# Per-engine tables of waits at PSUM tiles that are left out

### Which function is being tuned?

```python
x = _layernorm(x + _L0_gnn_ref(x, adj, ...), axis=-1)
x = _layernorm(x + _L1_gnn_ref(x, adj, L1_gnn_W, L1_gnn_b), axis=-1)
x = _layernorm(x + _L2_gnn_ref(x, adj, ...), axis=-1)
x = _layernorm(x + _L3_gnn_ref(x, adj, L3_gnn_W, L3_gnn_b), axis=-1)
# L0: twice attn = softmax(where(adj > 0, leaky(f1 + f2), NEG_INF)); elu(attn @ Wh), then the feed-forward part
# L1, L3: deg * (mi + b) + adj @ mj
# L2: softmax of masked q @ k.T * scale, @ v, @ Wo.T + bo
```

### What does the change do?

Each wait at a PSUM tile now carries a name: what is waited for ("filled", "read" or "vacant"), "last " where it is the tile of batch b-1, and the tile. A wait whose name stands in the table IMPLIED of its engine is not issued. By the change's own description these are waits which another wait of the same engine has already. No computing instruction, no order and no place is changed. The other hunks only add `"last "` to the calls with `b - 1`, as the last hunk here does.

```diff
--- before.py
+++ after.py
@@ -36,6 +36,40 @@
 DEPTH = 4
 
 
+
+
+IMPLIED = {
+    mybir.EngineType.SP: frozenset((
+        "filled last f", "filled last wh00", "filled last wh01", "filled last wh10",
+    )),
+    mybir.EngineType.Pool: frozenset(),
+    mybir.EngineType.Activation: frozenset((
+        "filled last a", "filled last a3", "filled last av0", "filled last av1", "filled last av2",
+        "filled last av3", "filled last av_", "filled last e2_", "filled last e3", "filled last f",
+        "filled last k", "filled last m3_0", "filled last m3_1", "filled last o", "filled last o0",
+        "filled last o1", "filled last q", "filled last s3", "filled last s7", "filled last v",
+        "filled last w2_0", "filled last w2_1", "filled last wh00", "filled last wh01", "filled last wh10",
+        "filled last wh11", "filled last y", "filled t3_4", "filled wh00",
+    )),
+    mybir.EngineType.DVE: frozenset((
+        "filled e0", "filled e1", "filled e2", "filled last f2", "filled last o0", "filled last o1",
+        "filled last t1_2", "filled last t1_3", "filled last t2_", "filled last t3_5", "filled last t3_6",
+        "filled last t3_7", "filled last x2t", "filled last xt", "filled last y", "filled s3", "filled s5",
+        "filled s6", "filled s7", "filled t1_1", "filled t3_1", "read last m0", "read last m1", "read m0",
+        "read m1", "read m3_0", "read m3_1",
+    )),
+    mybir.EngineType.PE: frozenset((
+        "read k", "read m0", "read m3_0", "read o0", "read q", "read t1_0", "read t1_1", "read t3_0",
+        "read t3_1", "read t3_2", "read t3_3", "read t3_4", "read t3_5", "read t3_6", "read v", "read w2_0",
+        "read wh00", "read wh01", "read wh11", "read xt", "vacant a3", "vacant av0", "vacant av3", "vacant e0",
+        "vacant e1", "vacant e2", "vacant e2_", "vacant e3", "vacant f", "vacant f2", "vacant hid", "vacant k",
+        "vacant m3_0", "vacant q", "vacant s0", "vacant s1", "vacant s4", "vacant s5", "vacant t2_",
+        "vacant t3_5", "vacant t3_6", "vacant v", "vacant w2_1", "vacant wh01", "vacant wh10", "vacant wh11",
+        "vacant x2t", "vacant x3t", "vacant xt",
+    )),
+}
+
+
 class Banks:
 
 
@@ -64,24 +98,23 @@
             return sum(min(max(d, 0), self.n_batches) for d in done)
         return b * len(shifts) + (len(shifts) * shifts[i] - sum(shifts) + i + 1)
 
-    def filled(self, tile, b):
-        return self.full[self.place[tile][0]], self.count(tile, b)
-
-    def was_read(self, tile, b):
-        return self.read[self.place[tile][0]], self.count(tile, b)
+    def filled(self, tile, b, last=""):
+        return self.full[self.place[tile][0]], self.count(tile, b), f"filled {last}{tile}"
+
+    def was_read(self, tile, b, last=""):
+        return self.read[self.place[tile][0]], self.count(tile, b), f"read {last}{tile}"
 
     def vacant(self, tile, b):
         r, earlier = self.place[tile][0], self.count(tile, b) - 1
         if earlier == 0 and r == self.setup_bank:
 
             return self.setup_taken
-        return self.read[r], earlier
+        return self.read[r], earlier, "vacant " + tile
 
 
 def wait(eng, sem_value):
-
-    sem, value = sem_value
-    if value > 0:
+    sem, value, *bank = sem_value
+    if value > 0 and not (bank and bank[0] in IMPLIED[eng.engine]):
         eng.wait_ge(sem, value)
 
 
@@ -552,20 +585,20 @@
             def probs_t_1(b, h):
                 wait(act, banks.filled(f"t1_{h}", b))
 
-                wait(act, banks.filled(f"av{h - 2}", b) if h >= 2 else banks.filled(f"av{h + 2}", b - 1))
+                wait(act, banks.filled(f"av{h - 2}", b) if h >= 2 else banks.filled(f"av{h + 2}", b - 1, "last "))
                 nc.scalar.activation(pt1_h[:, h % 2], banks.half(f"t1_{h}"), ACT.Copy).then_inc(pt1_hi, 1)
 
             def probs_t_2(b):
                 wait(act, banks.filled("t2_", b))
 
-                wait(act, banks.filled("av_", b - 1))
-                wait(act, banks.filled("a", b - 1))
+                wait(act, banks.filled("av_", b - 1, "last "))
+                wait(act, banks.filled("a", b - 1, "last "))
                 nc.scalar.activation(pt2_h[:], banks.half("t2_"), ACT.Copy).then_inc(pt2_hi, 1)
 
             def probs_t_3(b, h):
                 wait(act, banks.filled(f"t3_{h}", b))
 
-                wait(act, banks.filled("o0", b) if h >= PT3 else banks.filled("o1" if h < HM - PT3 else "o0", b - 1))
+                wait(act, banks.filled("o0", b) if h >= PT3 else banks.filled("o1" if h < HM - PT3 else "o0", b - 1, "last "))
                 nc.scalar.activation(pt3[:, h % PT3], banks.half(f"t3_{h}"), ACT.Copy)\
                     .then_inc(banks.was_read(f"t3_{h}", b)[0], 1)
```

More of the change, by code:

```diff
@@ L294, in load_xt @@
                 for tile in ("wh00", "wh01", "wh10", "wh11", "f"):
-                    wait(sp, banks.filled(tile, b - 1))
+                    wait(sp, banks.filled(tile, b - 1, "last "))
                 sp.dma_start(xt_s[:], rows_of(xt, b)).then_inc(xt_loaded, 16)
@@ L387, in x2_const @@
                 pool.wait_ge(x2_ready, b + 1)
-                wait(pool, banks.was_read("o", b - 1))
+                wait(pool, banks.was_read("o", b - 1, "last "))
                 nc.gpsimd.tensor_tensor(x2b[:], x2[:], both(BO), ALU.add).then_inc(x2b_ready, 1)
@@ L481, in xt_upper @@
                 for tile in ("wh00", "wh01", "wh10", "wh11", "f"):
-                    wait(act, banks.filled(tile, b - 1))
+                    wait(act, banks.filled(tile, b - 1, "last "))
                 nc.scalar.activation(xt_h[:], xt_s[:], ACT.Copy).then_inc(xt_hi, 1)
@@ L488, in feats_copy @@
                 for h in (2 * half, 2 * half + 1):
-                    wait(act, banks.filled(f"av{h}", b - 1))
+                    wait(act, banks.filled(f"av{h}", b - 1, "last "))
                 nc.scalar.activation(feats_h[:, t, half * 512:(half + 1) * 512], banks.ap(tile)[:], ACT.Copy)\
@@ L583, in heads_upper @@
                 wait(act, banks.was_read(f"av{h}", b))
-                wait(act, banks.filled("w2_0", b - 1))
-                wait(act, banks.filled("w2_1", b - 1))
+                wait(act, banks.filled("w2_0", b - 1, "last "))
+                wait(act, banks.filled("w2_1", b - 1, "last "))
                 nc.scalar.activation(heads_h[:, 2 * h:2 * h + 2], elu1[:, h % 2], ACT.Copy).then_inc(heads_hi, 1)
@@ L590, in elu_relu_2 @@
                 wait(act, banks.filled("av_", b))
-                wait(act, banks.filled("y", b - 1))
+                wait(act, banks.filled("y", b - 1, "last "))
                 nc.scalar.activation(out2_t[:], banks.half("av_"), ACT.Relu, scale=-1.0).then_inc(elu2_relu, 1)
@@ L621, in qk_upper @@
                 for h in (3, 7):
-                    wait(act, banks.filled(f"s{h}", b - 1))
+                    wait(act, banks.filled(f"s{h}", b - 1, "last "))
                 for m in range(K):
@@ L628, in att_copy @@
                 wait(act, banks.filled(f"o{g}", b))
-                wait(act, banks.filled("o", b - 1))
+                wait(act, banks.filled("o", b - 1, "last "))
                 nc.scalar.activation(att_t[:, g], banks.ap(f"o{g}")[:, 0:N], ACT.Copy).then_inc(banks.was_read(f"o{g}", b)[0], 1)
@@ L651, in mj1_upper @@
                 wait(act, banks.filled("av_", b))
-                mj_upper(b, f"m{t}", t, mj1_h, banks.filled("a", b - 1), mj1_hi)
+                mj_upper(b, f"m{t}", t, mj1_h, banks.filled("a", b - 1, "last "), mj1_hi)
             def mj3_upper(b, t):
-                mj_upper(b, f"m3_{t}", t, mj3_h, banks.filled("a3", b - 1), mj3_hi)
+                mj_upper(b, f"m3_{t}", t, mj3_h, banks.filled("a3", b - 1, "last "), mj3_hi)
             def queries(b):
@@ L828, in feats2_lower @@
                 dve.wait_ge(feats2_hi, b * T + t + 1)
-                wait(dve, banks.filled("f2", b - 1))
+                wait(dve, banks.filled("f2", b - 1, "last "))
                 nc.vector.tensor_copy(coeff2[:, t].rearrange("p (c r) -> p c r", r=2),
@@ L865, in logits_1 @@
                 wait_all(banks.filled("e3", b), banks.filled(f"e{h}", b),
-                           banks.filled(f"t1_{h - 2}", b) if h >= 2 else banks.filled(f"t1_{h + 2}", b - 1))
+                           banks.filled(f"t1_{h - 2}", b) if h >= 2 else banks.filled(f"t1_{h + 2}", b - 1, "last "))
                 lowest(f"e{h}", b, p1[:, h % 2], gat_mask, low1[:, h % 2])
@@ L873, in logits_2 @@
             def logits_2(b):
-                wait_all(banks.filled("e2_", b), banks.filled("t2_", b - 1), banks.filled("y", b - 1))
+                wait_all(banks.filled("e2_", b), banks.filled("t2_", b - 1, "last "), banks.filled("y", b - 1, "last "))
                 lowest("e2_", b, p2, gat_mask, low2)
@@ L881, in logits_3 @@
             def logits_3(b, h):
-                before_h = banks.filled(f"t3_{h - R3}", b) if h >= R3 else banks.filled(f"t3_{6 + h if h < 2 else 5}", b - 1)
```

(11 more changed lines are left out.)

### Where does the old version spend its time?

One profiled execution on the slowest core, in us unless ns is written; L12 is line 12 of the kernel. 1 busy time (PEld: TensorE's weight loads), 2 busy tenths in 40 slices (PEclk: granted clock), 3 DMA queues, 4 the chain that ended last, 5 costly groups with the idle time before them and its releaser, 6 DMA issues.

```text
span 1716.8 us, 40642 instructions
## 1 busy us (share of the span) xinstructions
PE 1643.1 (96%) x13184; PEld 1443.2 (84%) x13184; DVE 1338.1 (78%) x4502; ACT 1372.1 (80%) x3755; POOL 1003.4 (58%) x937
## 2 busy tenths in 40 slices
PE   6779999999999999999999999999999999999985
PEld 5668898888889888889888888988888898888864
DVE  4467888877888887888888778888778888877774
ACT  4568888888888888888888888888888888888753
POOL 1356666556666555666655566665556665556642
PEclk9899999999999999999999999999999999999998
DMA  6000000000000000000000000000000000000000
GB/s 213 7 7 14 14 20 20 20 14 14 18 15 20 20 19 10 17 14 20 20 20 14 13 20 14 20 20 20 14 14 20 14 20 20 20 12 15 8 14 13
DMA packets 34366, 36.10 MB, mean 21 GB/s; under 512 B 2416, under 2 KB 33520, under 8 KB 34160
## 3 DMA queue, kind: packets, MB, share of 16 engines
q1 hardware_dynamic: 32416, 31.93, 6.1%
q10 hardware_dynamic: 1744, 1.58, 0.3%
HBM read 25.12 MB, written 8.39 MB: 20 GB/s over the span
## 4 chain that ended last, share of the span: by engine, by line
PE 79%; ACT 10%; DVE 4%; issue 4%; POOL 2%; DMA 1%; ACTq 0%; POOLq 0%; DVEq 0%
PE bank L1166 48%; PE bank L1183 12%; PE bank L1307 3%; PE bank L1343 3%; PE bank L1370 3%; PE bank L1288 3%; PE bank L1276 3%; DVE x L925 3%; ACT p L528 2%; ACT pt L569 2%; ACT g_key L510 2%; PE bank L1290 2%; ACT p L524 1%; ACT g_query L511 1%; ACT var_eps L476 1%
## 5 line engine op out<-in xcount | busy, mean ns | idle before, releaser
L342 POOL TENSOR_TENSOR p<-p,inv 128x512 f32<-128x512 f32 x416 | 443.7, 1067 | 361.2 <-DVE inv L890 361.0
L528 ACT ACTIVATE p<-p,nmax 128x256 f32<-128x256 f32 x832 | 414.0, 501 | 68.4 <-DVE nmax L856 60.2
L1183 PE MATMUL bank<-ident_s,p 128*128 128x128 f32 x1664 | 251.5, 277 | 9.0 <-POOL p L342 5.3
L1183 PEld LDWEIGHTS bank<-ident_s,p 128*128 128x128 f32 x1664 | 194.1, 142 | 41.9 <-POOL p L342 22.5
L856 DVE CUSTOM_DVE_ANT_0 p<-bank,att_mask 128x256 f32<-128x256 f32 x512 | 192.5, 417 | 22.6 <-PE bank L1183 15.6
L925 DVE TENSOR_SCALAR x<-x,mean_var,rstd 128x256 f32<-128x256 f32 x320 | 186.2, 624 | 25.4 <-POOL rstd L357 23.6
L357 POOL TENSOR_TENSOR rstd<-var_eps,minus_half 128x2 f32<-128x2 f32 x160 | 112.0, 700 | 150.1 <-ACT var_eps L476 150.1
L376 POOL TENSOR_TENSOR heads_l<-elu,heads_h 128x512 fp32r<-128x512 f32 x128 | 167.6, 1311 | 18.1 <-ACT heads_h L587 13.8
L856 DVE CUSTOM_DVE_ANT_0 p<-bank,gat_mask 128x256 f32<-128x256 f32 x320 | 122.3, 419 | 70.5 <-PE bank L1209 39.4
L1166 PE MATMUL bank<-pt_h,feats_h 128*128 128x256 f32 x512 | 153.0, 299 | 5.9 <-DVE pt_l L838 5.9
L528 ACT ACTIVATION_READ_ACCUMULATOR p<-p,nmax 128x1 f32 x832 | 158.5, 190 | 0.0
(11 more groups left out here) (167 smaller groups left out, 5302.1 us busy)
## 6 DMA issues: line engine op xcount, KB each, us to landing
xt_l_given<-in_xt_dram SPq DMA_DIRECT2D x32, 256.0 KB, 2.7
x_s<-in_x_dram SPq DMA_DIRECT2D x32, 256.0 KB, 2.7
out_dram<-x SPq DMA_DIRECT2D x32, 256.0 KB, 2.2
wout_l_given<-in_w_out_dram SPq DMA_DIRECT2D x2, 512.0 KB, 8.7
l_l_given<-in_l_wt_dram SPq DMA_DIRECT2D x4, 256.0 KB, 8.1
rows<-in_row_vectors_dram SPq DMA_DIRECT2D x1, 640.0 KB, 9.1
wh_l_given<-in_w_heads_dram ACTq DMA_DIRECT2D x2, 256.0 KB, 4.4
wh_l_given<-in_w_heads_dram SPq DMA_DIRECT2D x2, 256.0 KB, 4.0
```

Of the source, the lines that this page charges most:

```text
L342: nc.gpsimd.tensor_tensor(probs, probs, spread(inv), ALU.mult).then_inc(done, 1)
L528: last = nc.scalar.activation(probs[:, t], probs[:, t], ACT.Exp, bias=nmax[:, t:t + 1], scale=scale, accum_out=sums[:, t:t + 1])
L1183: ins = nc.tensor.transpose(banks.half(tile)[:, k, rows_cut(t)], src[:, t, rows_cut(k)], ident[:])
```

### How long did it take before?

| | before |
|---|---|
| time, median of 3 | 1720.87 us (1720.59 to 1722.19) |
| profiled execution | 1718.58 us, span 1716.8 us |
| instructions | 40642 |
| busy: TensorE matmul (PE) | 1643.1 us, 96% |
| busy: TensorE weight load (PEld) | 1443.2 us, 84% |
| busy: VectorE (DVE) | 1338.1 us, 78% |
| busy: ScalarE (ACT) | 1372.1 us, 80% |
| busy: GpSimd (POOL) | 1003.4 us, 58% |
| matmuls, and weight loads | 13184 each |
| granted TensorE clock, mean | 0.987 |

### What did the forecast say?

TensorE was taken as the bound. Terms of 0.18, 0.16 and 0.07 us sum to 0.41 us per batch, 13 us over 32 batches, less 3 us: 1711 us, range 1698 to 1719.5 us.

### Faster or slower?

Change in run time: -0.25%.

The kernel with the change took 1717.51 us, the kernel before 1721.91 us (medians of 11 runs each). The ratio is 0.9975 with a 95% interval of 0.9963 to 0.9987: 4.3 us faster, between 2.2 and 6.4 us. Single runs of either kernel spread over 10 us (before: 1716.9 to 1726.4 us), so only medians and intervals are compared here. The profiled execution took 1715.24 us, its span is 1713.3 us.

What follows compares the result with a forecast made beforehand.

Steps and rivals of the forecast that it cites:

- Which engine: Whole kernel: TensorE bounds it, busy for 96% of the span and holding 79% of the chain that ended last.
- pricing those two engines' waits at nothing: ScalarE and VectorE lose some 60 waits per batch; counted as nothing, as their queues mostly run ahead.
- The relief of the queue: TensorE's queue: 57 waits fewer, 65 to 85 ns each, about 4 us per batch, nearly all hidden behind queued matmuls.
- The entries to `scores`: Two entries per batch to the `scores` matmuls, behind six waits: 0.09 us lost at each, 0.18 us per batch.
- The entries to `pairs_1`, `pairs_2` and `attend_3`: Matmul entries where the chain runs over ScalarE and VectorE: same loss each, counted half, 0.16 us per batch.
- One wait less behind the late norm of x2: TensorE after the late x2, where it idles 15.2 us in all: one wait less gives 0.07 us per batch.
- The 3 us taken off: Deducted from the 13 us gain, as TensorE running earlier will wait longer for the norms.
- The forecast that the engines might shift against each other and lose time: TensorE meets x2's norm or GpSimd's product later: 0.1 us per batch beyond the gain, 1724 us; slower by over 0.2%: 0.04.

### Why the prediction had the side right and the size wrong

The prediction gave 1711 us from 1720.87 us, by 0.41 us per batch on TensorE. Measured were 1717.51 us, 4.3 us less (2.2 to 6.4 us). That this lies inside the stated 1698 to 1719.5 us is owed to the width of the range: the steps that make up most of the sum gave nothing. The main cause of the small gain: TensorE's queue gives up 131 us of issuing and nearly all of it lay behind matmuls that were already queued. In the full iterations the period fell from 50.47 to 50.44 us, 0.04 us per batch, a tenth of what was forecast. What gain there is came from fewer stalls at one place of TensorE's list in the full iterations, and the rest, by an estimate, from where the batches come in and go out.

- Which engine. Right, as far as it could be told: TensorE bounds the kernel. With those of its waits that the change leaves out issued four times, the kernel took 10.0 us more (6.9 to 13.2); with ScalarE's or VectorE's four times it took what it had taken before (ratios 1.0002 and 0.9999, each to within about 0.2%), so pricing those two engines' waits at nothing was right within about 1 us each. Left out alone, TensorE's waits brought 2.6 us, with an interval that just reaches zero.
- The relief of the queue, forecast as 4 us per batch: the size is right, 38.5 instructions of 106 ns are 4.1 us, but by luck. The 65 to 85 ns per wait were read from idle times of the weight loads that are not caused by waits. That nearly all of it hides behind queued matmuls was right.
- The entries to `scores`, 0.09 us each, 0.18 us per batch: this is the step that failed. The gap was read as the cost of six waits, since the profile's releaser was "issue". With four of the six gone the starts are still 0.21 us apart, with four of them issued four times (18 waits) 0.20 to 0.21 us, and the weight loads ahead of `pairs_1`, with one wait in place of five, still idle 0.38 us (0.39 before). The gap belongs to the change of matmul shape from 128 rows to 32 or 4 rows. The test was at hand in the trace before: the first matmul of the message sum (`aggregate_1`), with three waits and no change of shape, starts 0.12 us behind the matmul ahead of it, without a gap.
- The entries to `pairs_1`, `pairs_2` and `attend_3`, 0.16 us per batch, fail with it: their starts lie where they lay, within 0.001 us. (Half of 0.09 us for each is 0.14 us with three entries and 0.18 us with the four that a batch has, so the 0.16 us does not follow either.)
- One wait less behind the late norm of x2 (the second residual sum, which TensorE transposes as soon as it is there), 0.07 us per batch: not seen. The start to start into these transposes is 0.65 us in both traces.
- What was not foreseen: the full iterations lose 0.1 to 0.3 us in some batches when TensorE's queue falls behind at one place of its list (the transposes of the second head's attention and the feed-forward part behind them), 3.4 to 3.8 us behind the start of an instruction fetch, and the more the later the fetch ends. This sum is 1.3 us in the trace before and 0.35 us after, and carries the 0.9 us that the full iterations gained (1353.57 to 1352.65 us over the same 10,986 matmuls). Four more kernels with TensorE's waits as before took 1354.2 to 1355.6 us for that stretch; by the mean of the five, 1354.45 us, the gain is 1.8 us.
- Where batches come in and go out, which the prediction gave no price of its own: with all the waits that the change leaves out issued four times there alone, the kernel took 5.3 us more (2.8 to 7.9), a third of which is 1.8 us for the change if it is linear, which is not shown. That there TensorE has little queued, so that the issue of waits is seen, is the likely reason; no run told the engines or the clock apart in this stretch.
- The 3 us taken off since TensorE would meet the norms earlier: not seen in the change, where the matmuls ahead of the norm came no earlier. The mechanism is real in the other direction: with TensorE's waits four times, 0.26 of 0.50 us lost per batch came out of its idle time for the norm of x2.

The two parts give 1 to 2 us and about 1.8 us, 3 to 4 us together, inside the measured 2.2 to 6.4 us; the second part is an estimate and not a measurement of the change. The forecast that the engines might shift against each other and lose time did not come.

### What carries over to other kernels?

Price a wait that is always met by where it stands, not by its number: with a dense queue 38 semaphore instructions fewer per batch were worth 0.04 us, and what they were worth stood where the queue had little lead: behind instruction fetches that ended late, and, by the estimate above, at the ends of the pipeline. An "issue" gap on TensorE has to be compared with a group of the same matmul shape and fewer waits before the waits are blamed. To weigh a cost that is below the spread of runs, multiply it on one engine at a time, and line up two traces by the number of the matmul, which showed 0.04 us per batch where the times of whole runs showed 0.25% plus or minus half of that. Where a stall comes only in some batches, set its size against what differs between the batches, here the end of the fetch.

### What did the runs show of the hardware that was not expected?

- A change of matmul shape from 128 rows to 32 rows costs 0.09 us in starts, with two waits ahead of it as with six or 18.
- An instruction fetch for TensorE (16 KB, 0.9 to 1.4 us, about each 15 us) is followed 3.4 to 3.8 us later by a stall of 0.1 to 0.3 us in some batches, at one place of the list. Whether it is followed by one went by its end: at less than 2.54 us ahead of the place 25 of 25 batches stalled, at more 0 of 16.
- TensorE's queue took 4.1 us per batch less or 8 us per batch more of semaphore instructions (43046 - 40642 = 2,404 more with those waits issued four times, 75 per batch, of 106 ns) with only 0.04 us less and 0.28 us more in the period. In proportion to the first, the second would be 0.08 us: the cost rose faster than their number.
